# Masks loaded once and turned on TensorE, keys of the second group ahead of the first scores, the unmasked variant first, positions stored in two pieces

## The chip, the cores and the metric

The kernel runs on one core of a Trainium2 chip. The metric is the device time of one execution in microseconds (us); the time before is the median of three executions. A profile of one further execution gives the trace.

## The reference, cut to what matters

One transformer layer over 32 batches of 128 tokens, width 256: cross attention of 16 heads with an ALiBi bias from integer positions and a mask, then a feed-forward part whose butterfly stages are linear and are folded into weights while attention runs.

```python
x = x + xattn(layernorm(x), ctx, ctx, Wq, Wk, Wv, Wo, pos_q, pos_k, mask)
#   scores = Q @ K.T * scale - slope * (pos_q - pos_k)
#   scores = where(mask == 0, -inf, scores)
#   e = exp(scores - max(scores)); attn = e / (1 + sum(e)); out = (attn @ V) @ Wo.T
x = x + ffn(layernorm(x), ...)      # W_exp, butterfly, gelu, butterfly, W_con
mask = ones((32, 128, 128), int32)  # as setup_inputs draws it: nothing is masked
```

## The kernel before, in words

The 32 batches form eight groups of four batches (512 tokens). Attention is a software pipeline over steps -2 to 8. In step j the group j runs its **maxima** (scores, row maxima on VectorE), group j-1 **attends** (scores again, exp on ScalarE, values, output), group j+2 is **projected** (layer norm, queries) and group j+1 gets its keys and **values**. Each engine has its own `step(butterfly, maxima, attend, project, value)`, written out by hand; semaphores join them. Steps -2 and -1 are the opening. The feed-forward part follows behind a barrier of all engines.

Queries and keys come out as three bf16 parts each. SyncE stores them to `part_scr` in HBM (`store_parts`) and loads them back in another order as `q_stack` and `k_stack` (`load_stacks`, for each half two sides of 48, 32, 16 and 3 rows of 8 KB); the last rows are the positions from `pos_scr`. Groups of even number have their stacks in the region `attend_mem`, odd ones in `odd_stack_mem`. The maxima return by `move_max` (L520) as three more rows of `q_stack`, and the exp scores (105 rows, the maxima's have 102) wait for them. All DMAs are issued by SyncE in program order on one queue.

Masks are loaded in both orientations: for each group `mask_raw` (512 KB, L551) is loaded, and VectorE makes `mask_add` of it (L989), 0 or -2^100. TensorE puts that into the scores' bank ahead of the scores (L1024) in a variant of its program "with masks". A second variant leaves this out. Which one runs from step 1 on is decided by one flag: all masks are loaded once in one orientation (2 MB, L590, into the part of `x_all` of the last 16 batches), squared on ScalarE (L765), reduced to the least on VectorE (L984), and counted by a small matmul (L1233). The branch (L1239) is:

```python
with pe.If(any_masked > 0):
    pipeline(pe, partial(step, True), 1)
with pe.Else():
    pipeline(pe, partial(step, False), 1)
```

With these inputs the second body runs. `down_x` (1 MB, L572) is loaded at the end of SyncE's step 0; from step 1 on ScalarE (L750) and GpSimd mix its rows beside the exps. `x_all` gets the attention's output by L1001, which frees the banks of the next step's maxima.

Of the kernel before, what the change touches and what calls it, by code (L numbers as in the profile page):

```python
# [36 lines left out]
ALU = mybir.AluOpType  # L37
# [40 lines left out]
def build(nc, x, ctx_t, masks, pos, slopes, w_attn, w_exp_t, w_con, up_bias, out_bias,  # L78
# [4 lines left out]
    with ExitStack() as stack:  # L83
# [6 lines left out]
        def region(name, *lives):  # L90
# [28 lines left out]
        row_least = sb("row_least", [P, 1])  # L119
        row_masked = sb("row_masked", [P, 1])  # L120
        masked = sb("masked", [P, GB], I32)

        mask_squares = x_all[:, BATCHES // 2:, :].rearrange("p b n -> p (b n)")
        all_masks = mask_squares.bitcast(I32)
# [3 lines left out]
        mask_add = [sb(f"mask_add{r}", [P, 2, GB, P], BF16) for r in range(2)]  # L128
# [29 lines left out]
        (w_vh, w_vl, ch, cl, mask_raw, w1h, w1l) = region(  # L158
            "value_mem", [weight, weight, tokens, tokens, ((2, GB, P), I32)], [((KD, HID), F32R)] * 2)
# [21 lines left out]
        all_masks_in, squares_done, least_found, rows_found, masked_full, masked_ready = (  # L181
            sem(n) for n in ("all_masks_in", "squares_done", "least_found", "rows_found", "masked_full", "masked_ready"))
# [7 lines left out]
        mask_in = sem("mask_in")  # L190
# [38 lines left out]
        mask_ready = sem("mask_ready")  # L229
# [240 lines left out]
        with nc.Block() as block:  # L470
            @block.sync
            def _(sp):
# [7 lines left out]

                def store_parts(g, pieces):
# [7 lines left out]
                def load_stacks(g, attend, half):  # L489

                    r = g.start % 2
                    if half == 0:
                        if g.start == 0:
                            sp.wait_ge(pos_stored, 32)
                        if g.start == 1:
                            sp.wait_ge(w_split, 4)
                            load_ones(1)
# [25 lines left out]
                def step(butterfly, maxima, attend, project, value):  # L523
                    if attend:
                        move_max(attend, GB - 1)
                    if project and project.start + 1 < G:
                        load_x(project.n + 1, (project.start + 1) % 2)
                    if butterfly == "up blocks":
# [20 lines left out]
                    if g:  # L549
# [882 lines left out]
```

## Time and profile before

| what | value |
|---|---|
| three executions | 537.09, 537.36, 542.79 us; median 537.36 |
| profiled execution | 543.24 us, its span 541.5 us |
| mean granted TensorE clock in it | 0.938 |
| TensorE busy | 468.1 us, 86% of the span |
| VectorE, ScalarE, GpSimd busy | 321.7, 290.8, 179.7 us |
| DMA | 65.56 MB |

The profiled execution took 2 us more than its span from the first to the last instruction. It is as long as the longest of the three others and 5.9 us longer than their median.

### The profile page before, as it was taken

To read this page: it belongs to the slowest core of one execution; us is meant where nothing else is said; L and a number is where in the kernel's file an instruction comes from. 1 tells how busy PE (TensorE), PEld (TensorE's weight loads), DVE (VectorE), ACT (ScalarE), POOL (GpSimd) and SP (SyncE) were. 2 spreads that over 40 slices of the span, in tenths; PEclk is the share of its full clock that TensorE was granted. 3 is DMA by queue.
4 is the path that set the end of the run, shared out by engine and by line. 5 is a ranking of instruction groups with operands and counts; after the bars stand their busy time and mean duration, and the time that the engine had idled before them with its cause. 6 is when DMAs were issued, how large, how long until landed. Compare 5 with 4: busy or idle time off the path is not lost. (4 is left out here: it accounts for less than half of the span.)

```text
span 541.5 us, 11115 instructions
## 1 busy us (share of the span) xinstructions
PE 468.1 (86%) x4202; PEld 393.0 (73%) x4202; DVE 321.7 (59%) x655; ACT 290.8 (54%) x534; POOL 179.7 (33%) x314
## 2 busy tenths in 40 slices
PE   0845848998998989999888679799999999999996
PEld 0633636786876858787675367589999899999985
DVE  5974838377685785867838745454453535545442
ACT  2551326567576666666538636356455455555451
POOL 4332524836558366423406700110220303113010
PEclk9976979699898998999899879899999999999999
DMA  8979999975969859489794000001010100101011
GB/s 288 295 197 190 283 178 319 177 221 158 171 211 191 217 157 187 169 169 239 215 189 100 5 1 2 0 2 39 0 39 0 39 5 33 39 0 39 1 39 40
DMA packets 30943, 65.56 MB, mean 121 GB/s; under 512 B 5186, under 2 KB 22338, under 8 KB 27458
## 3 DMA queue, kind: packets, MB, share of 16 engines
q1 hardware_dynamic: 30900, 64.97, 46.9%
q8 instruction: 29, 0.48, 0.4%
q14 instruction: 14, 0.11, 0.1%
HBM read 47.00 MB, written 17.56 MB: 119 GB/s over the span
## 5 line engine op out<-in xcount | busy, mean ns | idle before, releaser
L834 DVE TENSOR_REDUCE neg_max<-psum 128x4 f32<-128x512 f32 x128 | 81.9, 682 | 39.6 <-PE psum L1029 39.1
L1341 PEld LDWEIGHTS psum<-attend_mem,attend_mem 128*128 128x128 f32 x768 | 98.0, 191 | 3.3
L1341 PE MATMUL psum<-attend_mem,attend_mem 128*128 128x256 f32 x768 | 100.2, 283 | 0.0
L1295 DVE TENSOR_TENSOR attend_mem<-odd_stack_mem,attend_mem 128x512 fp32r<-128x512 f32 x64 | 48.5, 758 | 83.1 <-ACT attend_mem L1281 83.1
L1329 PE MATMUL psum<-project_mem,value_mem 128*128 128x512 f32 x384 | 96.2, 392 | 1.4 <-PEq L470 1.4
L1280 ACT ACTIVATE odd_stack_mem<-psum,hid_bias 128x512 f32<-128x512 f32 x64 | 44.2, 690 | 86.9 <-PE psum L1329 85.4
L1329 PEld LDWEIGHTS psum<-project_mem,value_mem 128*128 128x128 f32 x384 | 69.1, 189 | 13.7 <-issue 1.6
L685 ACT ACTIVATE exps_mem<-psum 128x512 f32<-128x512 f32 x128 | 68.7, 592 | 18.6 <-PE psum L1029 18.5
L1261 POOL TENSOR_TENSOR odd_stack_mem<-x_all,bias_sum 128x1024 f32<-128x1024 f32 x8 | 19.2, 2396 | 155.3 <-DMA out_x<-odd_stack_mem 134.5
L1029 PE MATMUL psum<-attend_mem,attend_mem 102*128 102x128 bf16 (+1 forms) x512 | 44.7, 226 | 15.3 <-issue 7.8
L617 POOL TENSOR_TENSOR project_mem<-project_mem,project_mem 128x512 bf16<-128x512 f32 x32 | 37.5, 1183 | 47.2 <-ACT project_mem L725 47.2
L1029 PEld LDWEIGHTS psum<-attend_mem,attend_mem 102*128 102x128 bf16 (+1 forms) x512 | 32.3, 100 | 26.8 <-issue 16.0
L1029 PE MATMUL psum<-odd_stack_mem,odd_stack_mem 102*128 102x128 bf16 (+1 forms) x512 | 43.9, 226 | 7.2 <-ACT exps_mem L685 4.1
L1029 PEld LDWEIGHTS psum<-odd_stack_mem,odd_stack_mem 102*128 102x128 bf16 (+1 forms) x512 | 32.1, 101 | 16.0 <-issue 6.1
L1281 ACT ACTIVATE attend_mem<-psum,hid_bias 128x512 fp32r<-128x512 f32 x64 | 43.6, 681 | 0.0
L716 ACT ACTIVATE project_mem<-psum 128x512 bf16<-128x512 f32 x32 | 18.6, 594 | 22.6 <-PE psum L1088 22.6
L1088 PE MATMUL psum<-w_oh,exps_mem 128*128 128x256 f32 x128 | 27.1, 312 | 3.8 <-DVE exps_mem L970 2.3
L1088 PE MATMUL psum<-project_mem,project_mem 128*128 128x512 f32 x96 | 27.3, 439 | 3.2 <-DVE project_mem L964 3.2
L725 ACT ACTIVATE project_mem<-project_mem 128x512 bf16<-128x512 f32 x32 | 19.9, 630 | 17.1 <-DVE project_mem L859 17.1
L354 DVE TENSOR_SCALAR project_mem<-x_all,mean_var,rstd 128x256 f32<-128x256 f32 (+1 forms) x64 | 27.0, 478 | 1.5 <-POOL rstd L364 1.5
L1088 PE MATMUL psum<-value_mem,project_mem 128*128 128x512 f32 x96 | 27.8, 429 | 0.0
L1116 PE MATMUL psum<-ident,project_mem 128*128 128x128 f32 x64 | 13.6, 383 | 16.1 <-DVE project_mem L354 15.3
(105 smaller groups left out, 766.5 us busy)
## 6 DMA issues: line engine op xcount, KB each, us to landing
part_scr<-project_mem SPq DMA_DIRECT2D x32, 384.0 KB, 4.5
attend_mem<-part_scr SPq DMA_DIRECT2D x16, 384.0 KB
odd_stack_mem<-part_scr SPq DMA_DIRECT2D x16, 384.0 KB
x_all<-in_x SPq DMA_DIRECT2D x8, 512.0 KB, 3.6
project_mem<-in_ctx_t SPq DMA_DIRECT2D x8, 512.0 KB, 6.3
value_mem<-in_masks SPq DMA_DIRECT2D x8, 512.0 KB, 6.7
attend_mem<-part_scr SPq DMA_DIRECT2D x16, 256.0 KB
odd_stack_mem<-part_scr SPq DMA_DIRECT2D x16, 256.0 KB
```

The costliest lines, as they stand in the source:

```text
L354: last = nc.vector.tensor_scalar(xn[:, b, :], xg[:, b, :], mean_var[:, b, 0:1], rstd[:, b:b + 1], ALU.subtract, ALU.mult)
L617: nc.gpsimd.tensor_tensor(part(n, 2), rest[:, n % 2], part(n, 1), ALU.subtract)\
L685: nc.scalar.activation(exps[i % 2][:, 4 * q:4 * q + 4, :].rearrange("p h n -> p (h n)"), SLOT[0][:, q, :], ACT.Exp).then_inc(bank_free[0][ ...
L725: nc.scalar.activation(part(n, 1), rest[:, n % 2], ACT.Copy).then_inc(part2_done, 1)
L834: nc.vector.tensor_reduce(neg_max[:, n, b, 4 * q:4 * q + 4], SLOT[slot][:, q, :].rearrange("p (h n) -> p h n", n=P), AX_X, ALU.max, negate ...
L1029: last = nc.tensor.matmul(dst[:, j * P:(j + 1) * P], keep[0:rows, s, h, tok], move[0:rows, s, h, tok], start=(not with_masks and j == 0), ...
L1088: last = nc.tensor.matmul(dst, l, r_, start=(first_in_bank and i == 0), stop=(i == len(terms) - 1), skip_group_check=True)
L1280: nc.scalar.activation(gf[:, buf], HB[buf], ACT.Gelu, bias=hid_bias[:, c:c + 1])
L1281: nc.scalar.activation(gh[:, buf], HB[buf], ACT.Gelu, bias=hid_bias[:, c:c + 1])\
L1295: nc.vector.tensor_tensor(gl[:, buf], gf[:, buf], gh[:, buf].bitcast(F32), ALU.subtract)\
L1329: last = nc.tensor.matmul(HB[c % HID_BUFS], w[:, k, cols], t[:, k, :], start=(n == 0), stop=(n == 5))
L1341: last = nc.tensor.matmul(Y[b // 2][:, (b % 2) * DM:(b % 2 + 1) * DM], t[:, c % HID_BUFS, tok], w[:, c, :], start=(c == 0 and i == 0 and b ...
```

## The change

The masks reach the chip in one layout, tokens of queries on partitions, and are loaded once, 2 MB with 16 KB for each partition, in step -2. VectorE turns them at the end of step -1 into two bf16 tensors of 16 batches each. Where the exp scores need the other orientation, the mask itself is TensorE's stationary operand and the identity the moving one. The flag comes from eight matmuls that sum the masks (`count_masked`), a maximum and a comparison on VectorE; ScalarE's square is gone. In step 0 (`keys_ahead`) TensorE computes the keys of group 1 before the first scores, VectorE and GpSimd make their parts there too, and SyncE issues `move_max` of quarter 0 behind the stacks of the first half instead of ahead of them. The branch is turned round, so that the unmasked body stands first. The store of the positions is cut: groups 0 and 1 where it was, groups 2 to 7 a step later.

```diff
-                sp.dma_start(all_masks.rearrange("p (g n) -> p g n", g=G),
-                             masks[:, :, 0].rearrange("g p n -> p g n")).then_inc(all_masks_in, 16)
...
+                    if project and project.start == 0:
+                        sp.dma_start(all_masks.rearrange("p b n -> p (b n)"), masks).then_inc(all_masks_in, 16)
...
-                    if maxima:
+                    if maxima and attend:
                         move_max(maxima, 0)
                     if value:
                         load_stacks(value, attend, 0)
+                    if maxima and not attend:
+                        move_max(maxima, 0)
...
-                        wait_apart(sp, mask_ready, g.n)
-                        sp.dma_start(mask_raw.rearrange("p s b n -> p (s b n)"),
-                                     masks[bass.ds(g.n, 1)].rearrange("g p s n -> p (g s n)"))\
-                            .then_inc(mask_in, 16)
...
-                        for side in range(2):
-                            sp.dma_start(pos_scr[side].rearrange("a g h n -> (g h) a n"),
-                                         posp[:, side]).then_inc(pos_stored, 16)
+                        store_positions(0, 2)
                     if g:
                         for half in range(2):
                             wait_apart(sp, stack_in[g.start % 2][half], 16 * STACK_DMAS * round_of(g))
                         store_parts(g, (0, 1))
+                    if project and project.start == 1:
+                        store_positions(2, G)
...
-                        act.wait_ge(all_masks_in, 16)
-                        nc.scalar.activation(mask_squares, all_masks, ACT.Square).then_inc(squares_done, 1)
...
+                    keys_ahead = value and maxima and not attend
+                    if keys_ahead:
+                        for n in (2, 3):
+                            make_rest(value, n)
+                        dve.wait_ge(masked_full, 1)
+                        nc.vector.tensor_reduce(most_masked[:], TURN[0:GB, :], AX_X, ALU.max).then_inc(most_found, 1)
+                        dve.wait_ge(most_found, 1)
+                        nc.vector.tensor_scalar(masked[:], most_masked[:], 0.0, None, ALU.is_gt).then_inc(masked_ready, 1)
...
-                            dve.wait_ge(squares_done, 1)
-                            nc.vector.tensor_reduce(row_least[:], mask_squares, AX_X, ALU.min).then_inc(least_found, 1)
-                    if value:
-                        dve.wait_ge(mask_in, 16 * (value.n + 1))
-                        nc.vector.tensor_scalar(mask_add[value.start % 2][:], mask_raw[:], 0.0, MASKED,
-                                                ALU.is_equal, ALU.mult).then_inc(mask_ready, 1)
+                            dve.wait_ge(all_masks_in, 16)
+                            for n in range(2):
+                                nc.vector.tensor_scalar(mask_add[n][:], all_masks[:, BATCHES // 2 * n:BATCHES // 2 * (n + 1)],
+                                                        0.0, MASKED, ALU.is_equal, ALU.mult).then_inc(mask_ready, 1)
...
+                def count_masked():
+                    for n in range(G):
+                        half, quarter = divmod(n, G // 2)
+                        if quarter == 0:
+                            pe.wait_ge(mask_ready, half + 1)
+                        last = nc.tensor.matmul(TURN[0:GB, :], neg_ones[:, :],
+                                                mask_add[half][:, GB * quarter:GB * (quarter + 1), :].rearrange("p b n -> p (b n)"),
+                                                start=(n == 0), stop=(n == G - 1))
+                    last.then_inc(masked_full, 1)
...
+                    if keys_ahead:
+                        for i in range(2):
+                            keys(value, i)
+                        count_masked()
...
-                with pe.If(any_masked > 0):
-                    pipeline(pe, partial(step, True), 1)
-                with pe.Else():
-                    pipeline(pe, partial(step, False), 1)
+                with pe.If(any_masked < 1):
+                    pipeline(pe, partial(step, False), 1)
+                with pe.Else():
+                    pipeline(pe, partial(step, True), 1)
```

TensorE, from the last matmuls of step -1 into step 0, before. `value_mem_2` and `project_mem_8` are the context and the key weights, `attend_mem_1` and `attend_mem_0` the stacks of group 0:

```order
L1088 MATMUL psum<-project_mem_2,project_mem_6 128x512
L1233 MATMUL psum<-neg_half,row_masked 128x4
L1024 MATMUL psum<-mask_add,ident_bf 128x512
L1029 MATMUL psum<-attend_mem_1,attend_mem_0 128x128 x4
L1024 MATMUL psum<-mask_add,ident_bf 128x512
L1029 MATMUL psum<-attend_mem_1,attend_mem_0 128x128 x4
L1088 MATMUL psum<-value_mem_2,project_mem_8 128x512
```

The same place after:

```order
L1092 MATMUL psum<-project_mem_2,project_mem_6 128x512
L1092 MATMUL psum<-value_mem_2,project_mem_8 128x512
...
L1092 MATMUL psum<-value_mem_3,project_mem_8 128x512
L1140 MATMUL psum<-value_mem_4,neg_ones 4x512 x4
L1140 MATMUL psum<-late_masks,neg_ones 4x512 x4
L1029 MATMUL psum<-value_mem_4,ident_bf 128x512
L1033 MATMUL psum<-attend_mem_1,attend_mem_0 128x128 x4
```

All twelve key matmuls and the eight that count moved ahead of the first scores.

SyncE's queue, from the end of group 0's stacks (step -1) to the first stack of group 1 (step 0), before:

```order
L511 DMA attend_mem_1<-pos_scr 3x4096
L551 DMA value_mem_4<-in_masks 128x1024
L478 DMA project_mem_4<-in_ctx_t 128x1024
L486 DMA part_scr<-project_mem_5 128x3x512 x2
L474 DMA x_all<-in_x 128x1024
L486 DMA part_scr<-project_mem_5 128x3x512 x2
L520 DMA attend_mem_0<-max_rows 3x8x128 x2
L580 DMA odd_stack_mem_0<-in_ones 3x8192
```

and after:

```order
L516 DMA attend_mem_1<-pos_scr 3x4096
L476 DMA project_mem_4<-in_ctx_t 128x1024
L490 DMA part_scr<-project_mem_5 128x3x512 x2
L482 DMA pos_scr<-odd_stack_mem_4 96x3x512 x2
L472 DMA x_all<-in_x 128x1024
L490 DMA part_scr<-project_mem_5 128x3x512 x2
L584 DMA odd_stack_mem_0<-in_ones 3x8192
L584 DMA odd_stack_mem_1<-in_ones 6x8192
L513 DMA odd_stack_mem_0<-part_scr 48x4096
```

The mask load has gone out of this stretch, two stores of positions have come in, and the move of the first maxima left its place.

VectorE, the end of a step with output (here step 1 into step 2), before and then after:

```order
L977 TENSOR_TENSOR value_mem_3<-project_mem_4,value_mem_2 128x512
L989 TENSOR_SCALAR mask_add<-value_mem_4 128x1024
L859 SCALAR_TENSOR_TENSOR project_mem_3<-psum,project_mem_5 128x512 x2
L1001 TENSOR_TENSOR x_all<-psum,x_all 128x512 x2
L834 TENSOR_REDUCE neg_max<-psum 128x4 x2
```

```order
L988 TENSOR_TENSOR value_mem_3<-project_mem_4,value_mem_2 128x512
L862 SCALAR_TENSOR_TENSOR project_mem_3<-psum,project_mem_5 128x512 x2
L1006 TENSOR_TENSOR x_all<-psum,x_all 128x512 x2
L837 TENSOR_REDUCE neg_max<-psum 128x4 x2
```

One instruction less stands ahead of the residual add.

## Rows read from the trace of the kernel before

**Rows 1.** The page's second part: DMA's busy tenths in 40 slices of 13.5 us.

```profile
DMA  8979999975969859489794000001010100101011
```

**Rows 2.** Steps 0, 1, 3: us; PE, PEld, DVE, ACT, POOL busy; PEclk, DMA share, GB/s.

```profile
47.40:77.10 29.70, 19.64 (x139) 14.43 (x139) 18.29 (x36) 8.71 (x17) 11.27 (x27) 0.90 0.98 230
77.10:115.10 38.00, 35.49 (x365) 28.70 (x366) 23.56 (x50) 21.67 (x45) 18.33 (x37) 0.81 0.91 223
...
149.20:183.40 34.20, 31.26 (x366) 25.39 (x364) 24.61 (x53) 22.24 (x47) 20.69 (x39) 0.95 0.77 191
```

**Rows 3.** TensorE in order of time: start, duration, [idle before <- releaser].

```profile
34.19 4.33 PE L1088 MATMUL psum<-project_mem,project_mem 128*128 128x512 f32 x12 [1.79 <-DVE project_mem L964]
...
47.38 0.58 PE L1024 MATMUL psum<-mask_add,ident_bf 128*128 128x512 bf16 x1 [3.95 <-DMA attend_mem<-pos_scr]
...
66.40 2.91 PE L1088 MATMUL psum<-project_mem,project_mem 128*128 128x512 f32 x12
77.13 1.01 PE L1029 MATMUL psum<-attend_mem,attend_mem 105*128 105x128 bf16 x8 [7.82 <-issue]
```

**Rows 4.** The branch, L1239: duration in ns.

```profile
L1239 PEldq COMPARE_BRANCH  x1: 10133/10133/10133, 66.7 to 66.7; - x1
```

**Rows 5.** SyncE issues DMAs: start, time that the issues took.

```profile
35.39 1.25 SPq L508 DMA_DIRECT2D attend_mem<-part_scr  x3
...
41.93 0.36 SPq L551 DMA_DIRECT2D value_mem<-in_masks  x1
42.39 0.38 SPq L478 DMA_DIRECT2D project_mem<-in_ctx_t  x1
...
45.58 4.15 SPq L474 DMA_DIRECT2D x_all<-in_x  x1
...
59.54 1.64 SPq L520 DMA_DIRECT2D attend_mem<-max_rows  x2
...
63.44 1.24 SPq L508 DMA_DIRECT2D odd_stack_mem<-part_scr  x3
```

**Rows 6.** DMAs issued in 41 to 43 us: KB, us to landing.

```profile
value_mem<-in_masks SPq DMA_DIRECT2D x1, 512.0 KB, 16.0
project_mem<-in_ctx_t SPq DMA_DIRECT2D x1, 512.0 KB, 16.7
```

**Rows 7.** DMAs issued in 43.5 to 46 us.

```profile
part_scr<-project_mem SPq DMA_DIRECT2D x2, 384.0 KB, 16.0
x_all<-in_x SPq DMA_DIRECT2D x1, 512.0 KB, 16.8
```

**Rows 8.** VectorE, end of step -1.

```profile
36.53 4.41 DVE L984 TENSOR_REDUCE row_least<-x_all 128x1 f32<-128x4096 f32 x1
40.86 0.68 DVE L989 TENSOR_SCALAR mask_add<-value_mem 128x1024 bf16<-128x1024 int32 x1
```

**Rows 9.** ScalarE in the middle of step 1.

```profile
93.26 0.91 ACT L750 ACTIVATE down_tmp<-down_x,mixw 128x256 f32<-128x256 f32 x2 [1.33 <-DMA down_x<-in_w_con]
```

**Rows 10.** TensorE in the middle of step 1.

```profile
94.79 1.01 PE L1029 MATMUL psum<-attend_mem,attend_mem 105*128 105x128 bf16 x8 [1.52 <-ACT exps_mem L685]
```

**Rows 11.** TensorE where step 3 begins: its first two maxima's scores.

```profile
150.14 0.91 PE L1029 MATMUL psum<-odd_stack_mem,odd_stack_mem 102*128 102x128 bf16 x8 [0.29 <-DVE x_all L1001]
...
153.05 0.61 PE L1029 MATMUL psum<-odd_stack_mem,odd_stack_mem 102*128 102x128 bf16 x8
```

**Rows 12.** TensorE's waits by releaser: us in total, times, longest.

```profile
PE psum L1029 <- DVE x_all L1001: 1.4, 5, 0.3
```

**Rows 13.** The barrier behind attention, L470: ns, start.

```profile
L470 PEldq DRAIN  x1: 3387/3387/3387, 345.3 to 345.3; - x1
L470 DVEq DRAIN  x1: 730/730/730, 348.7 to 348.7; - x1
...
L470 PEldq EVENT_SEMAPHORE  x1: 51/51/51, 349.6 to 349.6; - x1
```

**Rows 14.** DMAs issued in 25 to 28 us.

```profile
part_scr<-project_mem SPq DMA_DIRECT2D x2, 384.0 KB, 2.5
```

More of the change, by code:

```diff
@@ L479, in load_ctx, with store_positions @@
                         .then_inc(ctx_in, 16)
+                def store_positions(first, end):
+                    for side in range(2):
+                        sp.dma_start(pos_scr[side, :, first:end].rearrange("a g h n -> (g h) a n"),
+                                     posp[HEADS * first:HEADS * end, side]).then_inc(pos_stored, 16)
                 def store_parts(g, pieces):
@@ L655, in step @@
                             split_max(maxima, u)
-                        if value and u == 0:
+                        if value and u == 0 and not keys_ahead:
                             third_parts(value, (2,))
@@ L659, in step @@
                             norm_rstd(pool, project.n)
-                        if value and u == 0:
+                        if value and u == 0 and not keys_ahead:
                             third_parts(value, (3,))
@@ L927, in step @@
                             norm_apply(dve, project.n, project.n)
-                        if value and i in (1, 2):
+                        if value and i in (1, 2) and not keys_ahead:
                             make_rest(value, i + 1)
@@ L1118, in turn_tokens, with keys @@
                         last.then_inc(bank_full[0][c], 1)
+                def keys(g, m):
+                    if m == 0:
+                        for c in range(2):
+                            pe.wait_ge(ctx_split[c], g.n + 1)
+                        if g.start == 0:
+                            pe.wait_ge(w_split, 2)
+                    wait(pe, pair_free[m], at(pair_table, "key", g))
+                    projection(PAIR_BANK[m], m, 1, ch, cl).then_inc(pair_full[m], 1)
+                def count_masked():
[7 more added lines that the diff above has]
+                    last.then_inc(masked_full, 1)
                 def exp_blocks(g, n):
@@ L1164, in step @@
                         pe.wait_ge(ones_in[1], 32)
-                    if maxima:
-                        pe.wait_ge(mask_ready, maxima.n + 1)
+                    keys_ahead = value and maxima and not attend
+                    if keys_ahead:
+                        for i in range(2):
+                            keys(value, i)
+                        count_masked()
                     for i in range(2 * GB + 3):
@@ L1175, in step @@
                                 pe.wait_ge(stack_in[maxima.start % 2][i // GB], 16 * STACK_DMAS * (round_of(maxima) + 1))
-                            score_half(*max_use(maxima, i), maxima.start % 2, i, SCORE_ROWS, False, with_masks)
-                        if value and i < 2:
-                            if i == 0:
-                                for c in range(2):
-                                    pe.wait_ge(ctx_split[c], value.n + 1)
-                                if value.start == 0:
-                                    pe.wait_ge(w_split, 2)
-                            wait(pe, pair_free[i], at(pair_table, "key", value))
-                            projection(PAIR_BANK[i], i, 1, ch, cl).then_inc(pair_full[i], 1)
+                            score_half(*max_use(maxima, i), maxima, i, SCORE_ROWS, False, with_masks)
+                        if value and i < 2 and not keys_ahead:
+                            keys(value, i)
                         if attend and half == 1 and n >= 1:
```

53 lines of the change are left out of this document (24 added, 29 removed).

## Prediction

> **What bounds the kernel now.** The chain of waits ends in the feed-forward part and there names TensorE alone; the change touches nothing of it, so I read the stretch before it. First the DMA line of the slices [rows 1]: it stands at 7 to 9 in the first nine slices, to 121 us, and at next to nothing from the 23rd on, 297 us. So the opening and steps 0 and 1 are to be read from the DMA queue, the later steps from the engines. The stretches say it in numbers [rows 2]: DMA is busy for 0.98 of step 0, in which TensorE works only 19.6 of 29.7 us; in step 3 DMA is at 0.77 and TensorE works 31.3 of 34.2 us. Then TensorE in order of time [rows 3]: it starts step 0 at 47.38, released by a stack's DMA after 3.95 us; then it stands from 69.3 to 77.13. The profile calls that wait of 7.82 us "issue", that is, it sees nobody to wait for; the branch explains it [rows 4]: TensorE's sequencer sat in L1239 from 66.7 for 10.13 us, to 76.87. The last view is that of what the queue does with a DMA [rows 6, 7]: one of 512 KB issued at 41.9 lands 16.0 us later, against 2.5 us for 384 KB at 25 us, when the queue was short [rows 14].
>
> **The long jump.** The unmasked body now stands right behind the branch, so the taken jump over the masked one goes. That does not give back 7.82 us, for the stacks of group 1 come at about the same time. They are not in the rows of TensorE, since the branch hid them; I take them from group 0. Its first half was issued from 35.39 [rows 5] and let TensorE go at 47.38 [rows 3], 12.0 us later; group 1's first half is issued from 63.44 [rows 5], into a queue as full, so an estimate for its landing is 63.44 + 12.0 = 75.4, and it is at the latest 77.13 or a little after, as the maxima's scores follow at once. So the jump alone is worth from 0 to 77.13 - 75.4 = 1.7 us. (The Trainium skill, page "Runtime: NRT & Kernel Launch", section "Instruction fetch mechanics", says that a taken branch whose target is not in the sequencer's window has to fetch it by a DMA before it goes on. The 10.13 us agree with it; if that fetch were all that is late there, the 7.82 us would come back whole, which is a rival below.)
>
> **What the queue has ahead of group 1's stacks.** What is issued behind group 0's stacks lands in order of issue [rows 5 to 7]: the masks land at 41.93 + 16.0 = 57.9, the context at 42.39 + 16.7 = 59.1, so 512 KB cost 1.2 us. The next x, issued at 45.58, lands at 62.4 [rows 6, 7]: between 59.1 and 62.4 there are two stores of 384 KB and 512 KB, so one store costs (3.3 - 1.2) / 2 = 1.05 us. The change takes the masks out (-1.2) and puts two stores of positions in, 2 x 288 KB (+1.6): +0.4 us. The keys ahead of the scores make parts 2 and 3 of group 1 some 10 us earlier than before, but they are stored behind this same queue, so the store's issue, not its landing, gets earlier: 0 us. The move of the first maxima, at 59.54 before [rows 5] and thus long landed, is now issued behind 3.2 us of stack issues, and the exp scores that open step 1 wait for it: between 0 and 1.5 us behind the stacks, +0.7. Sum for the start of step 1: between -1.7 + 0.4 = -1.3 and +0.4 + 1.5 = +1.9; my value is -0.6 + 0.4 + 0.2 from the middles, that is **0**.
>
> **The opening's compute.** VectorE loses 4.41 and 0.68 us [rows 8] and gains two comparisons of twice L989's size, 2 x 1.3 us; TensorE gains eight matmuls of 512 columns (at 4.33 / 12 = 0.36 us each [rows 3], 2.9 us) and gets twelve of keys earlier (4.3 us): 38.5 + 4.3 + 2.9 = 45.7, ahead of the 47.38 that the stack gives. Step 0 loses the keys between its scores, but its end has the wait until 77.13 behind it. ScalarE's square, VectorE's maximum of the counts, GpSimd's thirds: all of it lies in the waits of 3.95 and 7.8 us. 0 us; if that cover went, 2 us.
>
> **Step 1.** At 93.26 ScalarE gets `down_x` after 1.33 us of waiting, and TensorE waits 1.52 us for ScalarE's exps behind that [rows 9, 10]. `down_x` is queued behind the masks of the next group, whose 1.2 us go: -1.2, less nothing, as the start stays. Step 1 is 38.0 us long against 34.2 of step 3, at a granted clock of 0.81 against 0.95 [rows 2]. The cold start keeps its share; of the 2.5 us left beside the 1.3 I take -0.9, since that wait of TensorE stands ahead of the low stretch. Together **-2.1**, from 0 to -3.8.
>
> **Each step with output.** L989 stands in VectorE's queue ahead of the residual add L1001, and the first scores of maxima wait for that: 0.29 us at step 3's start, and the eight matmuls take 0.91 instead of 0.61 us because their second bank is late as well [rows 11]; five steps have the wait, 1.4 us in all [rows 12]. Without 0.6 us of L989 the first bank comes in time; the second waits for TensorE's own output product, so not all of 0.59 us comes back: 0.4 x 5 = **-2.0**, from -1.4 to -3.0 (0.68 each would be -3.4, which the second bank forbids). The comparison is nowhere replaced in these steps, and the missing loads of 512 KB shorten a queue that is at 0.77.
>
> **The end of attention.** The jump over the masked body is now at the end of the unmasked one. TensorE's sequencer is ahead there: it waits in its drain from 345.3 for 3.39 us, VectorE's drain ends at 349.46, and all go at 349.6 [rows 13]; so 4.2 us of a jump are hidden. The jump before took 10.13 us, in a queue where a DMA took 16.0 us; here DMA is idle, where one takes 2.5 us [rows 14]. I take 4.5 us, **+0.3**, between 0 and 10.13 - 4.2 = +5.9.
>
> **Sum.** 0 - 2.1 - 2.0 + 0.3 = -3.8 us: the profiled execution would go from 543.24 to 539.4. It is 5.9 us longer than the median, perhaps by its low stretch of the clock; all terms are differences and are carried over: 537.36 - 3.8 = **533.6 us**. From no change a measurement of this kernel can tell about 1%, 5.4 us, so this is within it.
>
> **Rivals.** (a) All of the branch's 7.82 us come back, because the stacks were there long before: 0 becomes -7.8, 525.8 us. For it speaks that the profile sees no other releaser; against it the 12.0 us of group 0. (b) The queue is all: the start of step 1 comes 1.5 us later, since the maxima's move lands behind the stacks, and `down_x` with it, so that step 1 gives nothing; only L989 counts: 537.36 + 1.5 - 2.0 + 0.3 = 537.2 us. For it speaks 0.98 of DMA in step 0. (c) The clock: without TensorE's wait at 94.79, and with a start of step 1 at 76, step 1 becomes as short as step 3, -3.8 - 1.1, and the rest as above: 530.8 us. (The Trainium skill, page "TensorE: Matmul & The Clock Gate", section "HAM oscillation — how this bites in real kernels", has TensorE's waits for DMA throttle what comes next; that the clock is 0.81 in step 1 and 0.95 in step 3 agrees.) (d) **Slower**: the jump at the end of attention costs the full 10.13 us again, because fetching takes that long in an idle queue too. Then +5.9 stands in place of +0.3, 539.2 us. It makes the kernel slower from 4.2 + 4.1 = 8.3 us for the jump on, and by over 1% only together with (b): 542.8 us. Against it speaks the landing of 2.5 us. (e) The branch does not get shorter by standing the other way, because the body behind it is fetched too: then only the -1.7 of the jump is missing, the start of step 1 is +1.1 us, and the time 534.7 us, inside my forecast.
>
> **Chances.** Forecast (531.5 to 536.0) 0.43; (a) 0.12; (b) 0.20; (c) 0.13; (d) 0.08, a quarter of it with (b); others 0.04. The range leaves out (a) and the far end of (d): 527.5 to 539.5, which takes in the step's bounds (-1.3 - 3.8 - 3.0 = -8.1, 529.3) and those above. Faster by over 1% (below 532.0): (a), (c) and an edge of the forecast, 0.29. Slower by over 1%: 0.07, from (d) and a disturbed clock. Within 1%: 0.64.
>
> **What would show it.** TensorE's wait before step 1 ends at 76 to 78 again, but by a DMA, not by "issue", and the branch takes well under 1 us; TensorE's keys and counts end before 46; the wait of ScalarE for `down_x` is below 0.3 us; the five waits for L1001 are gone or below 0.1; at the barrier TensorE's sequencer comes at about 349.8 on the old scale. I am wrong if step 1 starts before 74, if the opening's stacks come more than 2 us later than before, or if the end of attention shows a jump of 8 us.

## The result, and the profile after

The changed kernel takes 536.59 us (median of 20 runs, 534.54 to 537.78), the kernel before 539.15 us on the same chip (20 runs, 535.66 to 542.84). The ratio is 0.9944, 95% interval 0.9925 to 0.9962: 3.0 us less on a time of 537.36 us, that is 534.4 us (533.3 to 535.3), where 533.6 was forecast. (The quotient of the two medians is 0.9953, or 2.6 us; the ratio with its interval is what is used from here on.) One execution of all, of the kernel before_branch below, stands apart with 559.38 us at a granted clock of 0.819, against 0.935 to 0.949 in the other eleven, and is left out of its median and ratio. The profiled executions stand further apart, 543.24 and 536.83 us, because that of before was 4.1 us above its kernel's median.

Where those 6.4 us lie, by the starts of the steps in both traces: up to the start of step 1 +0.8; step 1 -3.3 (37.9 to 34.6 us); steps 2 to 5 -2.1 (34.16, 34.19, 34.23, 30.29 us before; 33.71, 33.63, 33.69, 29.72 after); step 6 -1.9; the rest of attention -1.5; the feed-forward part +1.6. The last three go with the granted clock rather than with an edit: step 6 stood at 0.95 before and stands at 1.00, and of a low stretch near the barrier more lies ahead of it before (0.90 in the last 32 us of attention, 0.95 after) and more behind it after (0.83 in the first 10 us of the feed-forward part, 1.00 before).

DMA moved 61.36 MB instead of 65.56, and its line of the slices has the same shape as before [rows 1]:

```profile
DMA  8669998996959769399990000001010110101011
```

The stretches of steps 0 and 1, with the columns of [rows 2]:

```profile
47.30:78.00 30.70, 19.55 (x128) 13.99 (x129) 16.66 (x33) 6.37 (x13) 8.90 (x25) 0.78 0.99 231
78.00:112.60 34.60, 32.06 (x365) 26.23 (x365) 23.20 (x50) 21.86 (x46) 18.75 (x38) 0.91 0.91 221
```

Step 0 is still the queue's (0.99), and step 1's granted clock rose from 0.81 to 0.91, while that of step 0, where TensorE waits for the queue anyway, fell from 0.90 to 0.78. TensorE in order of time, to be held against [rows 3]; L1140 are the matmuls that count the masks, L1029 puts the masks in, L1033 are the scores:

```profile
34.13 5.46 PE L1092 MATMUL psum<-project_mem,project_mem 128*128 128x512 f32 x12 [1.79 <-DVE project_mem L975]
39.38 3.08 PE L1092 MATMUL psum<-value_mem,project_mem 128*128 128x512 f32 x12
42.40 1.02 PE L1140 MATMUL psum<-value_mem,neg_ones 128*4 128x512 bf16 x4
43.26 1.03 PE L1140 MATMUL psum<-late_masks,neg_ones 128*4 128x512 bf16 x4
47.24 0.61 PE L1029 MATMUL psum<-value_mem,ident_bf 128*128 128x512 bf16 x1 [2.96 <-DMA attend_mem<-pos_scr]
...
77.96 1.01 PE L1033 MATMUL psum<-attend_mem,attend_mem 105*128 105x128 bf16 x8 [8.57 <-DMA attend_mem<-max_rows]
78.77 1.06 PE L1033 MATMUL psum<-odd_stack_mem,odd_stack_mem 102*128 102x128 bf16 x8
```

Keys and counts end at 44.3 us, ahead of the stack's DMA at 47.24. Step 1 opens at 77.96, no longer after "issue": its exp scores now wait for the maxima's move. The branch and the barrier behind attention, to be held against [rows 4, 13]; columns: count, least/median/greatest ns, first and last start:

```profile
L1257 PEldq COMPARE_BRANCH  x2: 99/1860/3621, 66.7 to 337.7; - x2
```

```profile
L468 DVEq DRAIN  x1: 730/730/730, 340.0 to 340.0; - x1
L468 PEldq DRAIN  x1: 68/68/68, 341.4 to 341.4; - x1
...
L468 PEldq EVENT_SEMAPHORE  x1: 51/51/51, 341.6 to 341.6; - x1
```

The first of the two, at 66.7, is the branch that falls through, 99 ns; the second is the jump over the masked body, 3.62 us at the end of attention. Nothing waits for 3.4 us in a drain any more, TensorE's sequencer comes last. The middle of step 1, ScalarE and TensorE, against [rows 9, 10]:

```profile
93.43 0.90 ACT L756 ACTIVATE down_tmp<-down_x,mixw 128x256 f32<-128x256 f32 x2
```

```profile
94.95 0.79 PE L1033 MATMUL psum<-attend_mem,attend_mem 105*128 105x128 bf16 x8
```

Both waits are gone. Where step 3 begins, against [rows 11]:

```profile
146.31 0.62 PE L1033 MATMUL psum<-attend_mem,attend_mem 105*128 105x128 bf16 x8
146.77 0.88 PE L1033 MATMUL psum<-odd_stack_mem,odd_stack_mem 102*128 102x128 bf16 x8
```

The wait of 0.29 us is gone, but the second row still takes 0.88 instead of 0.61 us. SyncE's queue in step 0, against [rows 5], and what SyncE itself waited for there:

```profile
44.40 6.46 SPq L482 DMA_DIRECT2D pos_scr<-odd_stack_mem  x2
50.90 3.04 SPq L472 DMA_DIRECT2D x_all<-in_x  x1
53.99 3.33 SPq L490 DMA_DIRECT2D part_scr<-project_mem  x2
...
63.38 1.24 SPq L513 DMA_DIRECT2D odd_stack_mem<-part_scr  x3
```

```profile
SPq L501 <- DMA pos_scr<-odd_stack_mem: 3.7, 1, 3.7
SPq L305 <- DMA part_scr<-project_mem: 1.6, 1, 1.6
```

The first stack of group 1 is issued at 63.38, as before (63.44). SyncE waits for two stores ahead of it, first 3.7 us for the positions' (L501), which it leaves at 61.1, then 1.6 us for that of group 1's parts (L305). The second wait ends last. These are the stores of parts that it waits for, issued at 53.99 here and at 56.26 in the kernel before:

```profile
part_scr<-project_mem SPq DMA_DIRECT2D x1, 384.0 KB, 9.3
```

```profile
part_scr<-project_mem SPq DMA_DIRECT2D x1, 384.0 KB, 7.1
```

They land at 63.3 and at 63.4, and the first stack is issued within 0.1 us of that in both kernels. The wait for the positions is hidden in front of it.

### The profile page after: what moved, and what is told of

It reads as the page before. It is cut to its first block and busy times, and to the rows that moved or that the text cites. A ratio compares the mean times of both kernels' runs of the same rounds, so it can differ in the third digit from the quotient of the medians.

```text
span 535.1 us, 11113 instructions
## 1 busy us (share of the span) xinstructions
PE 467.4 (87%) x4208; PEld 392.0 (73%) x4208; DVE 315.7 (59%) x648; ACT 287.2 (54%) x533; POOL 180.0 (34%) x315
## 2 busy tenths in 40 slices
DMA packets 28928, 61.36 MB, mean 115 GB/s; under 512 B 5091, under 2 KB 22243, under 8 KB 25315
## 5 line engine op out<-in xcount | busy, mean ns | idle before, releaser
L1347 PE MATMUL psum<-project_mem,value_mem 128*128 128x512 f32 x384 | 97.9, 397 | 2.1 <-PEq L468 2.1
L1347 PEld LDWEIGHTS psum<-project_mem,value_mem 128*128 128x128 f32 x384 | 70.2, 192 | 14.9 <-issue 2.3
L1033 PE MATMUL psum<-attend_mem,attend_mem 102*128 102x128 bf16 (+1 forms) x512 | 47.4, 233 | 14.4 <-DMA attend_mem<-max_rows 8.6
L1033 PEld LDWEIGHTS psum<-attend_mem,attend_mem 102*128 102x128 bf16 (+1 forms) x512 | 34.6, 105 | 27.1 <-issue 16.7
L1033 PE MATMUL psum<-odd_stack_mem,odd_stack_mem 102*128 102x128 bf16 (+1 forms) x512 | 44.0, 228 | 6.1 <-ACT exps_mem L691 3.9
L1033 PEld LDWEIGHTS psum<-odd_stack_mem,odd_stack_mem 102*128 102x128 bf16 (+1 forms) x512 | 32.5, 102 | 13.8 <-ACT exps_mem L691 5.7
L1092 PE MATMUL psum<-w_oh,exps_mem 128*128 128x256 f32 x128 | 25.3, 298 | 3.8 <-DVE exps_mem L981 2.3
L699 ACT ACTIVATE heads_t<-psum 128x512 f32<-128x512 f32 x32 | 19.1, 597 | 16.6 <-PE psum L1048 16.6
L1092 PE MATMUL psum<-value_mem,value_mem 128*128 128x256 f32 x192 | 26.5, 289 | 1.2 <-DVE value_mem L904 1.2
```

The source lines that it names most:

```text
L1033: last = nc.tensor.matmul(dst[:, j * P:(j + 1) * P], keep[0:rows, s, h, tok], move[0:rows, s, h, tok], start=(not with_masks and j == 0), ...
L1092: last = nc.tensor.matmul(dst, l, r_, start=(first_in_bank and i == 0), stop=(i == len(terms) - 1), skip_group_check=True)
L1347: last = nc.tensor.matmul(HB[c % HID_BUFS], w[:, k, cols], t[:, k, :], start=(n == 0), stop=(n == 5))
```

## The experiments

Twelve runs were made, in three groups, each group on one chip beside runs of the kernel before: after_again, max_first, pos_whole and branch_back (before: 540.67 us), then vector_back, before_branch, queue_load and all_four (539.10 us), then the other four (539.34 us). Medians are subtracted only within a group; across groups the ratios are compared. "Exp" and "maxima" are the starts of the first exp scores and the first maxima's scores of step 1 in the profile, "step 2" is that of step 2.

| kernel | median us (runs) | ratio to before, 95% | exp | maxima | step 2 |
|---|---|---|---|---|---|
| before | 539.15 (20) | 1 | 77.13 | 77.94 | 115.1 |
| after | 536.59 (20) | 0.9944 [0.9925, 0.9962] | 77.96 | 78.77 | 112.6 |
| after_again | 536.63 (12) | 0.9924 [0.9901, 0.9947] | 78.83 | 79.64 | 114.2 |
| vector_back | 539.36 (12) | 0.9994 [0.9963, 1.0025] | 78.13 | 78.94 | 113.9 |
| before_branch | 540.96 (11) | 1.0013 [0.9983, 1.0042] | 70.92 | 77.32 | 115.2 |
| branch_back | 534.74 (5) | 0.9885 [0.9847, 0.9924] | 79.01 | 79.81 | 115.0 |
| max_first | 534.71 (8) | 0.9908 [0.9872, 0.9944] | 71.65 | 78.10 | 113.5 |
| pos_whole | 534.09 (5) | 0.9878 [0.9841, 0.9915] | 75.83 | 76.63 | 111.0 |
| queue_load | 535.16 (11) | 0.9916 [0.9887, 0.9944] | 76.66 | 77.47 | 111.3 |
| keys_inside | 536.28 (8) | 0.9928 [0.9898, 0.9958] | 76.82 | 77.62 | 111.5 |
| keys_and_load | 536.34 (9) | 0.9928 [0.9897, 0.996] | 78.27 | 79.08 | 114.0 |
| all_four | 532.48 (6) | 0.9866 [0.982, 0.9911] | 76.86 | 77.67 | 112.6 |
| pos_max | 533.94 (4) | 0.9881 [0.9825, 0.9937] | 70.17 | 75.01 | 110.2 |
| three_masked_last | 532.09 (4) | 0.984 [0.9788, 0.9891] | 69.43 | 74.55 | 110.0 |

The second run of the changed kernel without an edit (after_again) says how far one profile can be trusted: its exp scores open 0.9 us later and its step 2 starts 1.6 us later than in the first. So one profile's opening is good to about a microsecond, and the ratio decides.

> The changed kernel once more, as the yardstick of this call. Both theories: 0.9944 of the kernel before, within 0.2%; step 1 starts at 78 us, released by the maxima's move.

**L989 put back on VectorE.** An unused comparison of the same size ahead of the residual add, in each step with output:

```diff
+                        if project.start > 2:
+                            nc.vector.tensor_scalar(early_masks[:, 0:8, :].rearrange("p b n -> p (b n)"),
+                                xh[:].rearrange("p a b -> p (a b)").bitcast(I32), 0.0, MASKED, ALU.is_equal, ALU.mult)
                         for n in range(2):
                             make_rest(project, n)
```

> The changed kernel with a comparison of 128 x 1024 on VectorE at the old place at the end of steps 1 to 5; its result is used by nothing. Theory (it delays the residual add and by it the first maxima's scores): TensorE waits 0.2 to 0.3 us for L1009 or so five times, steps 2 to 5 take 0.4 to 0.6 us more each, 0.3 to 0.5% slower than the changed kernel, 1.9 to 2.7 us. Rival (VectorE has slack there): the same time.

TensorE where step 3 begins, in that kernel:

```profile
148.03 0.62 PE L1035 MATMUL psum<-attend_mem,attend_mem 105*128 105x128 bf16 x8
148.94 0.91 PE L1035 MATMUL psum<-odd_stack_mem,odd_stack_mem 102*128 102x128 bf16 x8 [0.29 <-DVE x_all L1008]
```

The wait of 0.29 us comes back to the digit, steps 2 to 5 take 34.12, 34.09, 34.13 and 30.19 us, 0.4 to 0.5 more each, and the whole gain is gone: the ratio is 0.9994, against 0.9944 and 0.9924 of the changed kernel's two groups, and its interval overlaps neither of theirs. By the ratios this one edit is worth 2.7 to 3.8 us, and the changed kernel gains 3.0. Beside [rows 11] the new kernel's pair of rows also tells why the price is not the wait alone: the maxima's scores follow the exp scores after 0.46 us (146.31 to 146.77) and after 0.91 us here. The traces repeat that in each of steps 2 to 6: 0.46 us five times in after and in after_again, 0.88 to 0.92 us in vector_back and in the kernel before, together 2.2 us. The opposite edit, the comparison taken out of the kernel before, was not run.

**The unmasked body first, in the kernel before, and last, in the changed one.**

```diff
-                with pe.If(any_masked > 0):
-                    pipeline(pe, partial(step, True), 1)
+                with pe.If(any_masked < 1):
+                    pipeline(pe, partial(step, False), 1)
                 with pe.Else():
-                    pipeline(pe, partial(step, False), 1)
+                    pipeline(pe, partial(step, True), 1)
```

> The kernel before with the unmasked body first. Theory (the taken jump was hidden by the stacks): TensorE's exp scores of step 1 start at 69.3 to 70, the maxima's scores wait for the stack's DMA until 76.5 to 77.5, a gain of at most 1.4 us there, and a jump of 3.3 to 3.7 us at the end costs 0.7 us or more: within 0.3% of the kernel before. Rival (the whole wait of 7.8 us was the branch): 1.3% faster.

In that kernel group 1's stacks are issued as before, and TensorE goes through the branch and waits for others:

```profile
63.23 1.24 SPq L508 DMA_DIRECT2D odd_stack_mem<-part_scr  x3
```

```profile
70.92 1.12 PE L1029 MATMUL psum<-attend_mem,attend_mem 105*128 105x128 bf16 x8 [1.68 <-DVE project_mem L859]
77.32 1.03 PE L1029 MATMUL psum<-odd_stack_mem,odd_stack_mem 102*128 102x128 bf16 x8 [5.29 <-DMA odd_stack_mem<-pos_scr]
```

```profile
L1239 PEldq COMPARE_BRANCH  x2: 99/1693/3287, 66.7 to 342.6; - x2
```

The wait of 7.82 us has split into 1.68 and 5.29 us, the exp scores run 6 us earlier, and the maxima's scores start at 77.32 against 77.94; step 2 starts at 115.2 against 115.1, and the ratio is 1.0013. The jump over the masked body held TensorE where group 1's stacks would have held it.

> The changed kernel, with the masked body first again. Theory (the jump ahead of step 1 is hidden by the stacks, the one at the end costs a little): start of step 1 at 77.0 to 78.5 as in the changed kernel, the branch at L1254 or so takes about 10 us, and at the barrier behind attention TensorE's drain starts 2 to 4 us ahead of VectorE's again; the gap of TensorE there goes from 2.1 to 1.4 us. 0 to 0.3% faster than the changed kernel. Rival (the unmasked body first is what gained): 1% slower, start of step 1 after 80.

Here the jump is back in the changed kernel. It took 8.22 us from 67.1, and the exp scores waited until 79.01 all the same, for the maxima's move and not for the jump. At the end of attention the first matmul of the feed-forward part waits 1.4 us for the barrier, and 2.1 and 1.8 us in the two profiles of the changed kernel: that is what the jump there costs, 0.4 to 0.7 us.

```profile
PE psum L1347 <- PEq L468: 1.4, 1, 1.4
```

**The maxima's move ahead of the stacks again.**

```diff
-                    if maxima and attend:
+                    if maxima:
                         move_max(maxima, 0)
                     if value:
                         load_stacks(value, attend, 0)
-                    if maxima and not attend:
-                        move_max(maxima, 0)
```

> The changed kernel, with the move of the first maxima issued ahead of group 1's stacks again. Theory (the start of step 1 is set by that move, landing behind the stacks): TensorE starts the exp scores at 69 to 70 us and waits then for the stack's DMA with the maxima's scores, which start between 77.0 and 77.6 instead of 78.77; all later steps 1.2 to 1.7 us earlier, 0.25% faster than the changed kernel. Rival (the stacks themselves land at 78, the move is only the last by name): the maxima's scores start within 0.3 us of 78.7 and the time is the same.

```profile
71.65 0.90 PE L1031 MATMUL psum<-attend_mem,attend_mem 105*128 105x128 bf16 x8 [1.08 <-DVE project_mem L860]
78.10 1.03 PE L1031 MATMUL psum<-odd_stack_mem,odd_stack_mem 102*128 102x128 bf16 x8 [5.55 <-DMA odd_stack_mem<-pos_scr]
```

The exp scores run 6 us earlier, which takes them out of what follows, but the maxima's scores win no more than 0.7 us (78.10 against 78.77), since the stacks hold them. That lies between the theory (77.0 to 77.6) and its rival (78.7). By itself the move's place is not resolved in the time: the interval of this kernel overlaps those of the changed one.

**The positions stored in one piece.** The second store and SyncE's wait for it (L501) are gone, all groups are stored in step -2.

```diff
-                            sp.wait_ge(pos_stored, 64)
...
-                        store_positions(0, 2)
+                        store_positions(0, G)
...
-                    if project and project.start == 1:
-                        store_positions(2, G)
```

> The changed kernel, with all positions stored at once in step -2, as before. Theory (two stores of 288 KB stand in the full queue ahead of group 1's stacks, 1.6 us): step 1 starts 1.2 to 1.6 us earlier, at 76.5, and the kernel is 0.2 to 0.3% faster than the changed one; group 0's stacks land within 0.3 us of where they did. Rival (the early store delays the parts of group 0 by as much): group 0's stacks come 1 us later and nothing is gained.

```profile
SPq L305 <- DMA part_scr<-project_mem: 5.6, 1, 5.6
```

```profile
part_scr<-project_mem SPq DMA_DIRECT2D x1, 384.0 KB, 14.6
```

```profile
61.43 1.24 SPq L512 DMA_DIRECT2D odd_stack_mem<-part_scr  x3
```

SyncE now waits for the parts of group 1 alone. Their store, issued at 46.77, lands at 61.4, and the first stack follows at 61.43 instead of 63.38 and 63.81 in the two profiles of the changed kernel, 1.9 to 2.4 us earlier where the bytes of the two stores had been priced at 1.6. Group 0's stacks come as before (TensorE goes on at 47.16 against 47.24). Exp scores at 75.83, the earliest that still wait for the maxima's move, and step 2 at 111.0. The interval of its ratio, 0.9841 to 0.9915, lies below that of the changed kernel's first runs and overlaps that of its second. By the medians of one chip the single piece is 2.5 us better; but branch_back, of which nobody expects a gain, stands 1.9 us below the changed kernel as well, with five runs. So I take the sign from it together with the three kernels below, and leave the size in the time open.

**What keeps `down_x` late.** The forecast had named the masks' load ahead of it in the queue. So one load of 512 KB was put back at its place:

```diff
+                    if g and g.start == 2:
+                        sp.wait_ge(mask_ready, 2)
+                        sp.dma_start(all_masks.rearrange("p b n -> p (b n)")[:, 3072:4096], masks[:, 0:1024]).then_inc(extra_in, 16)
```

> The changed kernel with one load of 512 KB in step 0 where the masks of group 2 were loaded before. Theory (that load was ahead of down_x and kept ScalarE waiting in step 1): ScalarE waits for down_x 0.4 to 1.2 us, and step 1 is 36 to 38 us long instead of 34.6 to 35.4; 0.1 to 0.4% slower than the changed kernel. Rival (step 1 got shorter by the clock's phase alone): no wait for down_x, step 1 as in the changed kernel.

```profile
92.17 0.90 ACT L762 ACTIVATE down_tmp<-down_x,mixw 128x256 f32<-128x256 f32 x2
```

No wait for `down_x` (it is issued at 76.35 and lands 14.5 us later, at 90.9), step 1 34.6 us long, the time no longer than that of the changed kernel. The masks' load alone is not the cause, and my reason falls. Left was the place of the keys. Two more kernels put the keys of group 1 back between step 0's scores, the second with the load as well:

```diff
-                    keys_ahead = value and maxima and not attend
+                    first_scores = value and maxima and not attend
...
-                    if keys_ahead:
-                        for i in range(2):
-                            keys(value, i)
+                    if first_scores:
                         count_masked()
```

> The changed kernel with the keys of group 1 put back between step 0's scores, and their parts in VectorE's and GpSimd's old places; the counts stay ahead of the scores. In the changed kernel ScalarE had no wait for down_x, in the kernel before 1.3 us, and one more load of 512 KB in the queue did not bring the wait back. Theory K: the early keys do it, since the stores of parts 2 and 3 are then issued sooner. Then here ScalarE waits for down_x again by 1 us or more, step 1 is longer by 1 to 3 us than the 34.6 us of the changed kernel, and the time is 1 to 3 us above it. Theory N: the stores wait behind the same queue whatever the keys do, so nothing moves: the exp scores of step 1 open at 77 to 79 us, no wait for down_x, the time within 1 us.

> As the one before, and with one load of 512 KB at the place in step 0 from which the masks' load was taken. Theory K and N as there. Theory B: both together fill the queue as it was before the change, and only both bring the wait for down_x back (1 us or more, step 1 from 36 us up, time 2 us above the changed kernel). If the wait stays away here too, neither the early keys nor the masks' load is its cause.

With the keys alone ScalarE has no wait (`down_x` lands at 90.6). With both, ScalarE and TensorE in the middle of step 1:

```profile
93.73 0.91 ACT L763 ACTIVATE down_tmp<-down_x,mixw 128x256 f32<-128x256 f32 x2 [0.88 <-DMA down_x<-in_w_con]
```

```profile
95.27 0.79 PE L1039 MATMUL psum<-attend_mem,attend_mem 105*128 105x128 bf16 x8 [1.07 <-ACT exps_mem L698]
```

Both waits come back, at two thirds of their size before, and step 1 goes from 34.7 to 35.7 us. So theory B fits the waits in these profiles. Their size is not settled, as each rests on one profile: `down_x` lands at 93.7 in the last kernel against 90.9 in queue_load, but the context load at the head of the same queue, which neither edit moves, also lands later in it, at 58.5 against 56.9. For the time theory B doesn't hold: 536.34 and 536.28 us, both at 0.9928. What the wait is worth is below what these runs can tell.

**All that brings the stacks early.** Positions in one piece, maxima's move first, and in step 0 the parts of group 1 stored ahead of the load of the next x:

```diff
+                    parts_first = value and maxima and not attend
+                    if parts_first:
+                        store_parts(value, (2, 3))
                     if project and project.start + 1 < G:
                         load_x(project.n + 1, (project.start + 1) % 2)
```

With the masked body first (all_four), with the unmasked one first (three_masked_last), and the latter without this last edit (pos_max):

> The changed kernel with the positions stored at once in step -2, the maxima's move ahead of the stacks, the masked body first, and parts 2 and 3 of group 1 stored ahead of the load of the next x in step 0. Theory (the queue sets the start of step 1): the maxima's scores of step 1 start between 74.0 and 75.5 (78.8 less 1.6 for the positions, 0.7 for the move, 1.2 for x), provided that the branch, standing at 66.7 for 8 to 10 us, does not hold them; if it does, they start at 75 to 77. 530 to 532.5 us, 0.7 to 1.1% faster than the changed kernel. Rival (the three gains overlap): not faster than the kernel with the positions alone, 534.

> The changed kernel with the positions stored at once, the first maxima moved ahead of the stacks, and parts 2 and 3 of group 1 stored ahead of the next x, but with the unmasked body behind the branch as in the changed kernel. With all of this and the masked body first, step 1 opened at 76.86 us, held by a branch of 9.44 us. Theory J: now that the three edits bring the stacks early, the jump is what holds TensorE, and it is worth 1 to 2 us here: exp scores open at 75 to 76 us, released by a DMA, and the time is 1 to 2 us below the 532.5 us of the version with the jump. Theory Q: the stacks come at about 76.8 us anyway and the jump hid nothing: opening 76.5 to 77.5, the same time within 0.7 us.

> The changed kernel with the positions stored at once and the first maxima moved ahead of the stacks; nothing of the stores of the parts is moved. If the order of parts and x counts, step 1 opens here 0.5 to 1 us later than in the version that stores parts 2 and 3 first, and the time is that much longer; if it does not, both open at the same time within 0.3 us. Against the changed kernel, whose exp scores open at 78.8, I expect 75.5 to 77 and a time 2 to 3 us shorter.

TensorE into step 1, in all_four and in three_masked_last:

```profile
76.86 1.01 PE L1031 MATMUL psum<-attend_mem,attend_mem 105*128 105x128 bf16 x8 [6.87 <-issue]
```

```profile
69.43 0.91 PE L1031 MATMUL psum<-attend_mem,attend_mem 105*128 105x128 bf16 x8 [1.07 <-DVE project_mem L860]
74.55 1.03 PE L1031 MATMUL psum<-odd_stack_mem,odd_stack_mem 102*128 102x128 bf16 x8 [4.21 <-DMA odd_stack_mem<-pos_scr]
```

```profile
60.16 1.24 SPq L512 DMA_DIRECT2D odd_stack_mem<-part_scr  x3
```

The first stack is issued at 60.16 instead of 63.38, and the maxima's scores start at 74.55 instead of 78.77. Only now does the branch matter: with the masked body first it takes 9.44 us from 67.3, holds TensorE to 76.86 (again "issue"), and step 2 starts at 112.6 instead of 110.0. In the profile theory J holds, with 2.6 us, though its opening of 75 to 76 us is that of the maxima's scores (74.55), while the exp scores start at 69.43; the ratios, 0.9866 and 0.984, agree in sign, and their intervals overlap. The order of parts and x moves the maxima's scores by 0.5 us (75.01 to 74.55) and step 2 by 0.2; the medians (533.94, 532.09) differ by more, and the ratios' intervals overlap as well. three_masked_last is the best kernel of the study: 532.09 us, 1.6% below the kernel before (1.1 to 2.1%), and below the interval of the changed kernel.

## Why the time came out as forecast, and where its steps did not

The time was right: 534.4 us by the ratio, 533.6 forecast. Its reasons held in part.

**The sum.** -3.8 us was forecast, -3.0 (-2.0 to -4.0) measured. That it comes so near is in part luck: of its terms only that of L989 is resolved in the time, and in the profiles the start of step 1 came out above its term, step 1 below. That all terms carry over from one profiled execution to the median was too generous: two executions of one kernel differ by terms of this size.

**Start of step 1**, forecast 0 (-1.3 to +1.9): +0.8 in the first profile, +1.7 in the second. The 0 does not come out of its own parts: the middle of 0 to 1.7 is 0.85 and not 0.6, and the move stands at +0.7 where it is worked out and at +0.2 in the sum; by the middles it would have been -0.85 + 0.4 + 0.7 = +0.25. The jump's part rested on an estimate of 75.4 us for the stacks, 12.0 us behind their issue; in before_branch they let the maxima's scores go at 77.32, 14.1 us behind the issue at 63.23. So the jump is worth 0.6 us there (77.94 to 77.32) and nothing at step 2, and the reason, that the stacks hide the jump, is shown. The queue's part, +0.4, is -0.1 in the first profile: the first stack is issued at 63.38 instead of 63.44. The price of the positions in it was about right (pos_whole), and SyncE's new wait of 3.7 us for them adds nothing, since that for the parts ends later. The maxima's move behind the stacks does hold the exp scores (8.57 us at max_rows), as the step said, and gives back at most 0.7 us when it is moved (max_first). And the exp scores were mixed up with the maxima's: the exp scores need only group 0's stacks and maxima and could have started at 71 us, so "TensorE's wait ends at 76 to 78" was right for the changed kernel alone.

**The opening's compute**, forecast 0, end at 45.7: it ends at 44.3, the stack at 47.24. Right that it is covered, though the matmuls were priced too high: the keys took 3.1 us and not 4.3, the eight that count 1.9 and not 2.9. Two rows of VectorE at 1.22 us each stand for the two comparisons of "2 x 1.3 us":

```profile
36.47 1.22 DVE L995 TENSOR_SCALAR value_mem<-x_all 128x2048 bf16<-128x2048 int32 x1
37.60 1.22 DVE L995 TENSOR_SCALAR late_masks<-x_all 128x2048 bf16<-128x2048 int32 x1
```

**Step 1**, forecast -2.1: -3.3 in the first profile, -2.5 in the second (35.4 us). The sign and the vanished waits are right, the division is not settled. From the start of the step to ScalarE's instruction of 93 us it was 16.1 us before and is 15.5 after: `down_x` gave 0.7, not 1.2; in after_again, with 14.7 us, it gave 1.4. The rest lies in the second half, with the clock. These are the stretches from there to step 2 in before, before_branch, after and after_again; the last three numbers are the granted clock, DMA's share and GB/s:

```profile
93.30:115.10 21.80, 19.85 (x165) 16.67 (x166) 11.53 (x22) 12.87 (x27) 12.73 (x23) 0.77 0.82 169
```

```profile
93.40:115.20 21.80, 19.80 (x165) 16.64 (x165) 10.91 (x21) 12.80 (x27) 12.74 (x23) 0.77 0.85 165
```

```profile
93.40:112.60 19.20, 17.16 (x191) 14.49 (x188) 12.61 (x26) 13.17 (x29) 13.88 (x28) 1.00 0.95 190
```

```profile
93.40:114.20 20.80, 18.76 (x193) 15.71 (x190) 12.68 (x26) 13.42 (x30) 13.93 (x28) 0.92 0.90 180
```

The clock term, -0.9, was mis-sized: 1.0 to 2.6 us. Whether the wait for `down_x` causes the low stretch is open: vector_back and keys_and_load both stand at 0.92 there, and only the second has the wait. The cause that was given for the wait, the masks' load alone, was wrong (queue_load). And since the whole median gain goes away with the comparison alone (vector_back), this step's term cannot be seen in the time at all; the +0.8 to +1.7 at its start takes part of it back.

**L989**, forecast -2.0 (-1.4 to -3.0): -2.1 in steps 2 to 5, five times 0.45 us by the starts of the scores, -2.7 to -3.8 by the ratio of vector_back against those of the changed kernel, with the predicted mechanism. The second bank still comes late (0.88 us), as said. This is the step that carries the result.

**The end of attention**, forecast 4.5 us for the jump and +0.3: the jump took 3.62 us (3.29 to 3.68 in the ten other profiles that have it there), and TensorE's wait at the barrier grew by 0.7, or 0.4 in after_again.

**The rivals.** (a) All 7.82 us back, 525.8 us: refuted by before_branch, 1.0013. (b) Only the queue counts, 537.2 us, 0.9997: outside the interval, though its mechanism, the move behind the stacks, is there. (c) 530.8 us, 0.988: outside; step 1 did come near step 3 in the first profile (34.6 against 33.6 us), but the start did not come earlier, and in the second it stayed at 35.4. (d) 10 us of jump in an idle queue: refuted, 3.62 us. (e) The branch is as long either way, 534.7 us: its time lies within the interval, its mechanism does not, as the branch that falls through took 99 ns. Its start of step 1, +1.1, is nearer the measured +0.8 to +1.7 than the forecast's 0, but for another reason. On the jump that is taken the Trainium skill, page "Runtime: NRT & Kernel Launch", section "Instruction fetch mechanics", agrees with the traces: a taken branch whose target is not in the sequencer's window has to fetch it by a DMA before it goes on, and during the jump of after the queue for instructions moved one packet (columns: packets, MB, share of the engines' time), as in all_four during its 9.44 us:

```profile
q8 instruction: 1, 0.02, 2.1%
```

```profile
q8 instruction: 1, 0.02, 0.9%
```

The packet alone proves no fetch of the jump: before_branch has one in its stretch from 66.7 to 76.9 us too, where it falls through.

## What to carry to other kernels

A branch or an engine that the profile blames with "issue" need not be what the start waits for: ask what each consumer behind it needs, and when that lands, since here 7.8 us of "issue" were worth nothing until the loads behind them had been brought 3 us forward. When a store is cut in two, its second half delays all that stands behind it in a full queue by its bytes (1.6 us priced, 1.9 to 2.4 measured). A wait of the issuing engine is to be priced only if it ends last: the 3.7 us for the second store stood ahead of a wait for other data that ended 2.2 us later, and cost nothing. A small instruction ahead of the one that frees another engine's buffer (0.68 us on an engine that is busy 59% of the time) can be as much as the whole gain; put it back alone before crediting the larger edits.

## What the hardware showed that was not expected

- A taken jump over the masked body takes 3.3 to 3.7 us where DMA is idle (its share is 0.02) and 8.22 to 10.13 us in step 0, where DMA's share is 0.98 to 1.00; in both kinds the queue for instructions shows one packet (two in the kernel before). That a packet of the jump waits for busy DMA engines fits this, but was not tried by itself. A branch that falls through takes 0.1 us.
- The same kernel, profiled twice, has low stretches of the clock in other places: step 3 took 33.63 us in after and 32.13 us in after_again, with steps on both sides of it the same within 0.1 us. A difference of 1.5 us in one step of one profile is no evidence for an edit.
- One load of 512 KB more, in a queue at 0.99, did not make what stands behind it late enough to be seen (queue_load); the landings of `down_x` in all fourteen profiles lie between 13.8 and 18.0 us after issue.
